# Four edge stages of a graph network end with their last store in flight; the carry reads its column from SBUF

## The chip, the cores and the metric

One NeuronCore of one Trainium2 chip runs the whole program in one launch. The metric is the device time of one execution in microseconds (us). The engines are named as in the profile: PE (TensorE), PEld (its weight loads), DVE (VectorE), ACT (ScalarE), POOL (GpSimd) and SP (SyncE); "SPq" and "POOLq" in a row are the queues from which an engine issues its transfers.

## The reference

A graph of 12,500 nodes and 212,500 edges, the edges sorted by destination, passes four layers; each adds its result to the nodes' 64 features and normalizes them.

```python
edge_index = jnp.stack([src, dst])
x = _layernorm(x + _L0_gnn_ref(x, src, dst))                     # segment_sum(x[src] * w, dst)
x = _layernorm(x + _L1_gnn_ref(x, edge_index, edge_attr_16, ...)) # softmax over the edges of a node, weighted sum
x = _layernorm(x + _L2_gnn_ref(x, edge_index, ...))              # segment_sum(x[src], dst) @ W, batch norm, relu
x = _layernorm(x + _L3_gnn_ref(x, node_vec1, src, dst, edge_weight1, edge_attr_64, ...))  # softmax again, keys and values from edges
```

So each layer gathers rows of a node table by `src` and sums (or soft-maxes) them over runs of equal `dst`.

## The kernel before, in words

The edges are laid out over 128 partitions: partition p holds 1,664 consecutive edges (`COLS`), in 26 chunks (`CHUNKS`) of 64 (`STEP`). Each layer is an edge stage, a carry and a node stage.

**The edge stage** (`first_phase`, `attention_phase`, `sum_phase`, `transformer_phase`) gathers the source rows chunk by chunk, mostly by indirect transfers that POOL issues (L339, L1242, L724), and DVE runs scans along each partition (L352, L818) that restart where `dst` changes. After each chunk SP stores the running sums to a DRAM table: `run_sum` with 64 numbers an edge in the two sum stages, `run_softmax` with 72 in the two softmax stages (64 sums, 4 sums of weights, 4 maxima). In the sum stages the last chunk is not scanned but added column by column (`add_columns`, L371), and stored in three pieces of 32, 24 and 8 columns (`store_ring`, L385). In the softmax stages the last store is that of a whole chunk, 2,304 KB (L1220, L1756). SP then waits for all stores and the stage's block ends: all engines meet at a barrier, POOL clears the stage's semaphores (`Memory.clear`, L79), and all meet again (L80).

**The carry** (`carry_phase`, one after each edge stage) mends the node whose edges run across a partition's border. SP fetches the last column of the table into `end` (L856). POOL gathers into `row`, for each partition, the table row in which its first run of edges ends (L860, row numbers in `fixrow`, anywhere in the table). DVE puts `end` into `both` (L876, in the softmax stages L851 and L852 too), PE turns it (L933), DVE scans over the 128 partitions (L899 or L887 and L896), PE turns the result back (L937), DVE combines it with `row` (L918, or L905 to L916 with ACT's two exponentials) and POOL scatters `row` back into the table (L865). L905 and L918 are the first DVE instructions that wait for `row`. The blocks' instructions start with DVE's L872, L873 and L874, which need nothing.

**The node stage** gathers one table row per node (`gather_nodes`, L952), normalizes, and writes the next table.

Nothing is scheduled automatically: each engine's instructions stand in the order of the code, and every dependence is a semaphore wait written by hand. `g` holds the tiles that live through the whole program. Names in the profile: `first_`, `edges_`, `carry_`, `nodes_` are the stages' tiles, `g_` those of `g`.

Of the kernel before, what the change touches and what calls it, by code (L numbers as in the profile page):

```python
# [23 lines left out]
U32 = mybir.dt.uint32  # L24
U8 = mybir.dt.uint8
ALU = mybir.AluOpType
# [347 lines left out]


def store_ring(sp, ring, rows, store, s_scan, s_column, s_out, fetch):


    for ch in range(CHUNKS - 1):
        sp.wait_ge(s_scan, ch + 1)  # L380
        sp.dma_start(store[:, ch * STEP:(ch + 1) * STEP, :], rows[:, ch % ring, :, :]).then_inc(s_out[ch % ring], 16)
        fetch(ch)
    for a, b in ((0, STEP // 2), (STEP // 2, STEP - TAIL), (STEP - TAIL, STEP)):
        sp.wait_ge(s_column, b)
        sp.dma_start(store[:, (CHUNKS - 1) * STEP + a:(CHUNKS - 1) * STEP + b, :], rows[:, (CHUNKS - 1) % ring, a:b, :]  # L385
                     ).then_inc(s_out[(CHUNKS - 1) % ring], 16)
    for k in range(ring):
        sp.wait_ge(s_out[k], 16 * (len(range(k, CHUNKS, ring)) + (2 if k == (CHUNKS - 1) % ring else 0)))


def first_phase(nc, io, g, dram):
    with ExitStack() as stack:
# [25 lines left out]
        def _(sp):  # L418
# [47 lines left out]

            store_ring(sp, RING, rows, store, s_scan, s_column, s_out, fetch)

# [260 lines left out]
def sum_phase(nc, io, g, dram, tag, table, extra):  # L729
    with ExitStack() as stack:  # L730
# [15 lines left out]
        @block.sync  # L746
        def _(sp):
            sp.dma_start(src[:, 0:STEP], io["src"][:, 0:STEP]).then_inc(s_first, 16)
            sp.dma_start(src[:, STEP:COLS], io["src"][:, STEP:COLS]).then_inc(s_src, 16)
            sp.dma_start(near[:, :], dram["offset_sum"].unsqueeze(0)).then_inc(s_near, 16)  # L750
            sp.wait_ge(s_near, 16)

            def fetch(ch):

                n = ch + RING3 - 1
                if n < CHUNKS - 1:
                    k = n % RING3
                    if n >= RING3:
                        sp.wait_ge(s_out[k], 16 * (n // RING3))
                        sp.wait_ge(s_saved, n - RING3 + 1)  # L760
                    for i in range(by_sp(3, n)):
                        sp_column(sp, nc, near[:, number_row(n, i):number_row(n, i + 1)], rows[:, k, STEP - 1 - i, :], table, s_by_sp[k])

            for ch in range(1 - RING3, 0):
                fetch(ch)
            store_ring(sp, RING3, rows, store, s_scan, s_column, s_out, fetch)

# [54 lines left out]

def carry_phase(nc, g, dram, tag, softmax):

# [4 lines left out]
    with ExitStack() as stack:  # L829
        m = Memory(nc, stack, tag)  # L830
        end = m.sb("end", [P, width])
        row = m.sb("row", [P, width])
# [8 lines left out]
        ps = m.ps("ps", [P, 512])  # L841
        s_end, s_row, s_dve, s_pe, s_act, s_fixed = (m.sem("end_in"), m.sem("row_in"), m.sem("dve"), m.sem("pe"),
                                                     m.sem("act"), m.sem("fixed"))
        s_turned, s_ready, s_exp, s_mend = m.sem("turned"), m.sem("ready"), m.sem("exp"), m.sem("mend")
# [8 lines left out]

        @block.sync
        def _(sp):
            sp.dma_start(end[:, :], table.rearrange("(p j) f -> p j f", p=P)[:, COLS - 1, :]).then_inc(s_end, 16)  # L856

        @block.gpsimd
        def _(pool):
            pool.indirect_dma_start(out=row[:, :], out_offset=None, in_=table[:, :],  # L860
                                    in_offset=bass.IndirectOffsetOnAxis(ap=g["fixrow"][:, :], axis=0)
# [8 lines left out]
        def _(dve):  # L870
# [3 lines left out]
            step(nc.vector.tensor_copy(both[:, 2, :], g["through"][:, :].to_broadcast([P, sums])))  # L874
            dve.wait_ge(s_end, 16)
            step(nc.vector.tensor_copy(both[:, 0, :], end[:, 0:sums]))  # L876
# [27 lines left out]
            if softmax:  # L904
                step(nc.vector.tensor_copy(back[:, :, :], ps[:, 0:2 * sums].rearrange("p (n f) -> p n f", n=2)))  # L905
                widen(step, rpk, row[:, SUMS:SROW])

                step(nc.vector.tensor_scalar(end[:, 0:1], g["keep"][:, 0:1], BIG, -BIG, ALU.mult, ALU.add))
                step(nc.vector.tensor_scalar(back[:, 1, :], back[:, 1, :], end[:, 0:1], None, ALU.add))
                step(nc.vector.tensor_tensor(efac[:, 1, :], back[:, 1, :], rpk[:, :], ALU.max))  # L910
# [259 lines left out]
def attention_phase(nc, io, g, dram):  # L1170
    with ExitStack() as stack:
# [24 lines left out]
        def _(sp):  # L1196
# [19 lines left out]
            for ch in range(CHUNKS):  # L1216
                h = ch % 2

                sp.wait_ge(s_scan, ch + 3)
                sp.dma_start(store[:, ch * STEP:(ch + 1) * STEP, :], run[:, h, 1:STEP + 1, :]).then_inc(s_out[h], 16)  # L1220
                if ch < CHUNKS - 2:
                    sp.dma_start(attr[:, h, :, :], io["e16"][:, (ch + 2) * 8:(ch + 3) * 8, :]).then_inc(s_attr[h], 16)
                fetch(ch + RING2 - 1)
            for h in range(2):
                sp.wait_ge(s_out[h], 16 + 16 * (CHUNKS // 2))

# [20 lines left out]
        def _(dve):  # L1247
# [49 lines left out]
            for ch in range(CHUNKS):  # L1297
                chunk(ch // 2, ch % 2)

        @block.scalar  # L1300
# [378 lines left out]
def transformer_phase(nc, io, g, dram):  # L1679
# [4 lines left out]
    with ExitStack() as stack:  # L1684
# [32 lines left out]
        def _(sp):  # L1717
# [24 lines left out]
            def chunk(c, h, last):  # L1742
# [12 lines left out]
                sp.wait_ge(s_scan, ch + 2)  # L1755
                sp.dma_start(store[:, ds(ch * STEP, STEP), :], run[:, h, 1:STEP + 1, :]).then_inc(s_out[h], 16)  # L1756

            every_chunk(chunk)
            for h in range(2):
                sp.wait_ge(s_out[h], 16 + 16 * (CHUNKS // 2))  # L1760

# [14 lines left out]
        def _(dve):  # L1776
# [106 lines left out]
            for head_ in range(HEADS):  # L1883
                last = sum_scans(1, head_)
            last.then_inc(s_scan, 1)

        @block.scalar
# [153 lines left out]
def program(nc, io, out):  # L2041
# [9 lines left out]
    with ExitStack() as stack:  # L2051
# [6 lines left out]
                 has=m.sb("has", [P, BLKS]), lastrow=m.sb("lastrow", [P, BLKS], U32),  # L2058
                 firstrow=m.sb("firstrow", [P, BLKS], U32), root_in=m.sb("root_in", [P, BLKS]))
        first_phase(nc, io, g, dram)  # L2060
        carry_phase(nc, g, dram, "carry1", False)
        first_nodes_phase(nc, io, g, dram)
        attention_phase(nc, io, g, dram)
        carry_phase(nc, g, dram, "carry2", True)
        attention_nodes_phase(nc, io, g, dram)
        sum_phase(nc, io, g, dram, "edges3", dram["x2"], network_extra)
        carry_phase(nc, g, dram, "carry3", False)
        batchnorm_phase(nc, io, g, dram)
        transformer_phase(nc, io, g, dram)
        carry_phase(nc, g, dram, "carry4", True)  # L2070
        result_phase(nc, io, g, dram, out)
# [66 lines left out]
```

## Time and profile before

| | |
|---|---|
| median of 3 runs | 9201.39 us (9200.03 to 9203.79) |
| profiled execution | 9196.41 us, its span 9194.6 us |
| POOL, DVE, PE busy | 73%, 53%, 34% of the span |
| transfers | 413,941 packets, 949.30 MB, 103 GB/s on average |
| seams between edge stage and carry | at about 2052, 4359, 6559 and 8975 us of the span |

Times of the trace are counted from the start of the span. A timeline row gives the start, the duration (of a merged group from its first start to its last end), the engine, the line and the operation with its tiles, and in square brackets how long the engine sat idle before it and what it was waiting for. The page's shares are averages over stages with different limits; what the change is worth is read from the seams.

### The profile page before, as it was taken

How to read it: one execution, taken by the hardware profiler on the slowest of the kernel's cores; microseconds unless marked ns; L12 is line 12 of the kernel's file. 1: busy time of each engine (PE TensorE's matmuls, PEld its weight loads, DVE VectorE, ACT ScalarE, POOL GpSimd, SP SyncE). 2: the span in 40 equal slices, each digit the busy share in tenths (PEclk: the TensorE clock that was granted, in tenths of full speed). 3: DMA queues.
4: the chain of work that ended last, by engine and by line, in shares of the span. 5: the costliest groups of instructions: out<-in, count | busy, mean ns of one | idle time of the engine just before them, and what ended most of it. 6: DMA issues, size and time to landing. Idle time of an engine off the chain costs nothing. (4 is left out here: it accounts for less than half of the span.)

```text
span 9194.6 us, 108931 instructions
## 1 busy us (share of the span) xinstructions
PE 3134.8 (34%) x14951; PEld 2026.8 (22%) x14951; DVE 4893.3 (53%) x13905; ACT 860.0 (9%) x1678; POOL 6757.9 (73%) x7064
## 2 busy tenths in 40 slices
PE   5532221001000000000154555444135666666661
PEld 4422111001000000000011111111024545545541
DVE  9999665222233333333512222222259999999984
ACT  5300000000000000000122222112010000000000
POOL 7777777777777777776677777777757777777764
PEclk9999999996555555555576677666567666767775
DMA  1234434351233232322234333434143444443331
GB/s 48 69 128 126 124 100 127 106 197 55 51 71 80 62 71 71 79 62 73 89 101 127 110 101 110 119 110 119 59 112 133 143 143 143 143 143 130 132 106 55
DMA packets 413941, 949.30 MB, mean 103 GB/s; under 512 B 190546, under 2 KB 211458, under 8 KB 385871
## 3 DMA queue, kind: packets, MB, share of 16 engines
q0 software_dynamic: 225760, 239.45, 11.9%
q1 hardware_dynamic: 95699, 359.10, 11.8%
q10 hardware_dynamic: 91806, 344.51, 11.1%
q14 instruction: 591, 4.84, 0.2%
q8 instruction: 85, 1.39, 0.1%
HBM read 503.73 MB, written 438.76 MB: 103 GB/s over the span
## 5 line engine op out<-in xcount | busy, mean ns | idle before, releaser
L724 POOL DMA_INDIRECT edges_rows<-table,edges_idx x1632 | 1541.5, 945 | 501.3 <-issue 497.1
L339 POOL DMA_INDIRECT edges_rows<-x,edges_src x1608 | 1517.4, 944 | 514.5 <-issue 490.4
L1242 POOL DMA_INDIRECT edges_rows<-table,edges_src x1602 | 1515.4, 946 | 489.4 <-issue 488.8
L339 POOL DMA_INDIRECT first_rows<-table,first_src x1301 | 1250.2, 961 | 397.1 <-issue 397.1
L352 DVE TENSOR_TENSOR_SCAN edges_rows<-edges_keep,edges_last,edges_rows 128x64 f32<-128x64 f32 x1536 | 373.9, 327 | 1463.6 <-DMA edges_rows<-x,edges_src 1463.6
L818 DVE TENSOR_TENSOR_SCAN edges_at<-edges_factors,edges_at 128x64 f32<-128x64 f32 x3432 | 844.2, 325 | 0.0
L1337 PE MATMUL edges_score<-edges_w_edge,edges_attr 128*128 128x32 f32 x416 | 94.0, 402 | 1924.7 <-DMA edges_attr<-in_e 1924.7
L160 PE MATMUL first_count<-first_oh_lo,first_oh_hi 128*98 128x128 bf16 x3328 | 404.2, 315 | 784.9 <-DVE first_oh_lo L134 784.9
L1935 PE MATMUL edges_turned<-g_ident,edges_rows 128*128 128x128 f32 x1664 | 513.4, 400 | 389.3 <-DMA edges_rows<-table,edges_idx 298.9
L352 DVE TENSOR_TENSOR_SCAN first_rows<-first_flags,first_last,first_rows 128x64 f32<-128x64 f32 x1536 | 373.9, 327 | 498.5 <-issue 180.6
L1491 PE MATMUL edges_pre<-edges_hid,edges_fc 128*128 128x512 f32 x416 | 361.8, 966 | 789.9 <-ACT edges_hid L1445 789.8
L1274 DVE TENSOR_TENSOR edges_delta<-edges_rows,edges_at 128x256 f32<-128x256 f32 x26 | 11.2, 431 | 1094.4 <-issue 1016.6
L160 PEld LDWEIGHTS first_count<-first_oh_lo,first_oh_hi 128*98 128x98 bf16 x3328 | 360.4, 202 | 828.8 <-DVE first_oh_lo L134 828.8
L1950 PE MATMUL edges_keys<-edges_w_kv,edges_weight 128*128 128x128 f32 x1664 | 414.5, 338 | 335.6 <-DVE edges_weight L1833 331.4
L1337 PEld LDWEIGHTS edges_score<-edges_w_edge,edges_attr 128*128 128x128 f32 x416 | 90.6, 331 | 1928.1 <-DMA edges_attr<-in_e 1808.1
L1938 PE MATMUL edges_turned<-g_ident,edges_at 128*64 128x128 f32 x3328 | 462.2, 366 | 0.0
L1935 PEld LDWEIGHTS edges_turned<-g_ident,edges_rows 128*128 128x128 f32 x1664 | 329.4, 248 | 565.8 <-DMA edges_rows<-table,edges_idx 314.5
L818 DVE TENSOR_TENSOR_SCAN edges_run<-edges_factors,edges_run 128x64 f32<-128x64 f32 x1728 | 428.4, 327 | 0.0
L818 DVE TENSOR_TENSOR_SCAN edges_run<-edges_falls,edges_run,edges_rows 128x64 f32<-128x64 f32 x1664 | 411.7, 328 | 0.9
L134 DVE TENSOR_TENSOR first_oh_lo<-first_iota,first_flags 128x1408 bf16<-128x1408 bf16 (+1 forms) x208 | 404.9, 1947 | 0.0
L1950 PEld LDWEIGHTS edges_keys<-edges_w_kv,edges_weight 128*128 128x128 f32 x1664 | 317.2, 238 | 381.1 <-DVE edges_weight L1833 343.7
L1950 PE MATMUL edges_values<-edges_w_kv,edges_weight 128*128 128x128 f32 x1664 | 387.5, 322 | 0.0
(307 smaller groups left out, 6081.9 us busy)
## 6 DMA issues: line engine op xcount, KB each, us to landing
run_softmax<-edges_run SPq DMA_DIRECT2D x52, 2304.0 KB
at_dst<-first_zeros ACTq DMA_DIRECT2D x26, 4224.0 KB
edges_at<-at_dst ACTq DMA_DIRECT2D x26, 4224.0 KB
edges_rows<-table SPq DMA_DIRECT2D x4096, 0.3 KB
edges_rows<-table SPq DMA_DIRECT2D x4096, 0.2 KB
edges_rows<-x SPq DMA_DIRECT2D x3968, 0.2 KB
edges_rows<-table ACTq DMA_DIRECT2D x3840, 0.3 KB
edges_attr<-in_e ACTq DMA_DIRECT2D x26, 2048.0 KB
```

What stands on the lines that cost most here:

```text
L134: nc.vector.tensor_tensor(hist["oh_lo"][:, s, 0:own, :], hist["iota"][:, :].unsqueeze(1).to_broadcast([P, own, P]), bc(lo, P), ALU.is_equa ...
L160: last = nc.tensor.matmul(hist["count"][0:HI, c0:c0 + P], hist["oh_hi"][:, s, u, :], hist["oh_lo"][:, s, u, :], start=False, stop=False, s ...
L339: pool.indirect_dma_start(out=rows[:, k, u, :], out_offset=None, in_=table, in_offset=bass.IndirectOffsetOnAxis(ap=src[:, ch * STEP + u:ch ...
L352: last = nc.vector.tensor_tensor_scan(out=line, data0=keep, data1=line, initial=last_row[:, (ch - 1) % 2, f:f + 1] if ch else 0.0, op0=ALU ...
L724: pool.indirect_dma_start(out=rows[:, slot, u, 0:width], out_offset=None, in_=table, in_offset=bass.IndirectOffsetOnAxis(ap=idx[:, slot, u ...
L818: return nc.vector.tensor_tensor_scan(out=flat[:, ds(f + rw, STEP, rw)], data0=keep, data1=dflat[:, ds(df, STEP, dw)], initial=flat[:, ds( ...
L1242: pool.indirect_dma_start(out=rows[:, k, u, :], out_offset=None, in_=dram["table1"], in_offset=bass.IndirectOffsetOnAxis(ap=src[:, ch * ST ...
L1337: last = nc.tensor.matmul(score[:, h, k * 8 * HEADS:(k + 1) * 8 * HEADS], attr[:, h, k, :], w_edge[:, :], start=True, stop=True)
L1491: nc.tensor.matmul(pre[1][:, r % 2, :], w[1][:, :], hid[0][:, r % 2, :], start=True, stop=True).then_inc(s_mm[1], 1)
L1935: nc.tensor.matmul(out, rows[:, h, j:j + 2, :].rearrange("p a f -> p (a f)"), g["ident"][:, :], start=True, stop=False, skip_group_check=True)
L1938: last = nc.tensor.matmul(out[a * FEAT:(a + 1) * FEAT, :], at[:, h, 1 + j + a, FEAT:2 * FEAT], g["ident"][:, :], start=False, stop=a == 1, ...
L1950: last = nc.tensor.matmul(bank[:, i % 2, k * P:(k + 1) * P], weight[:, h, 4 * i + k, :], w_kv[:, part * P:(part + 1) * P], start=True, sto ...
```

## The change

The edge stages no longer wait for their last store. It counts on a semaphore of its own, `s_stored`, that lives through the whole program, and so does the new tile `g["end"]` (128 partitions x 72 numbers, 288 bytes each). DVE copies the last column of running sums from the edge stage's own tile into it, behind the last scan or add, and counts `s_end`. The carry has no SP block and no `end` tile: DVE reads `g["end"]`, POOL waits for `s_stored` ahead of its gather of `row`, and one number that had been kept in `end` gets a tile `mask`. As `g` now owns semaphores, they are cleared, with a barrier behind, at the end of the program.

```diff
@@ add_columns (sum stages, end) @@
+    dve.wait_ge(s_column, STEP)
+    nc.vector.tensor_copy(g["end"][:, 0:FEAT], rows[:, k, STEP - 1, :]).then_inc(g["s_end"], 1)
@@ store_ring @@
     for a, b in ((0, STEP // 2), (STEP // 2, STEP - TAIL), (STEP - TAIL, STEP)):
         sp.wait_ge(s_column, b)
         sp.dma_start(store[:, (CHUNKS - 1) * STEP + a:(CHUNKS - 1) * STEP + b, :], rows[:, (CHUNKS - 1) % ring, a:b, :]
-                     ).then_inc(s_out[(CHUNKS - 1) % ring], 16)
+                     ).then_inc(s_out[(CHUNKS - 1) % ring] if b < STEP else g["s_stored"], 16)
     for k in range(ring):
-        sp.wait_ge(s_out[k], 16 * (len(range(k, CHUNKS, ring)) + (2 if k == (CHUNKS - 1) % ring else 0)))
+        sp.wait_ge(s_out[k], 16 * (len(range(k, CHUNKS, ring)) + (1 if k == (CHUNKS - 1) % ring else 0)))
@@ carry_phase @@
-        end = m.sb("end", [P, width])
+        end = g["end"][:, 0:width]
+        mask = m.sb("mask", [P, 1])
...
-        @block.sync
-        def _(sp):
-            sp.dma_start(end[:, :], table.rearrange("(p j) f -> p j f", p=P)[:, COLS - 1, :]).then_inc(s_end, 16)
-
         @block.gpsimd
         def _(pool):
+            pool.wait_ge(g["s_stored"], 16 * stage)
             pool.indirect_dma_start(out=row[:, :], out_offset=None, in_=table[:, :],
...
-            dve.wait_ge(s_end, 16)
+            dve.wait_ge(g["s_end"], stage)
             step(nc.vector.tensor_copy(both[:, 0, :], end[:, 0:sums]))
@@ attention_phase (transformer_phase in the same way) @@
-                sp.dma_start(store[:, ch * STEP:(ch + 1) * STEP, :], run[:, h, 1:STEP + 1, :]).then_inc(s_out[h], 16)
+                sp.dma_start(store[:, ch * STEP:(ch + 1) * STEP, :], run[:, h, 1:STEP + 1, :]
+                             ).then_inc(s_out[h] if ch < CHUNKS - 1 else g["s_stored"], 16)
...
-                sp.wait_ge(s_out[h], 16 + 16 * (CHUNKS // 2))
+                sp.wait_ge(s_out[h], 16 + 16 * (CHUNKS // 2 - h))
...
+            dve.wait_ge(s_scan, CHUNKS + 2)
+            nc.vector.tensor_copy(g["end"][:, :], run[:, 1, STEP, :]).then_inc(g["s_end"], 1)
@@ program @@
+                 end=m.sb("end", [P, SROW]), s_stored=m.sem("last_stored"), s_end=m.sem("end_copied"))
```

On SP, from the last stores of the attention stage over the carry to the node stage's first load, the order before is (`carry_end` is the fetched column):

```order
L1220 DMA run_softmax<-edges_run 128x4608
L1222 DMA edges_attr<-in_e 128x1024
L1220 DMA run_softmax<-edges_run 128x4608 x2
L1171 UNCONDITIONAL_BRANCH
L854 UNCONDITIONAL_BRANCH
L856 DMA carry_end<-run_softmax 128x72
L829 UNCONDITIONAL_BRANCH
L1357 UNCONDITIONAL_BRANCH
L1359 DMA nodes_x<-x 128x6272
```

and with the change (the line numbers behind it are two or three higher):

```order
L1220 DMA run_softmax<-edges_run 128x4608
L1223 DMA edges_attr<-in_e 128x1024
L1220 DMA run_softmax<-edges_run 128x4608 x2
L1171 UNCONDITIONAL_BRANCH
L1360 UNCONDITIONAL_BRANCH
L1362 DMA nodes_x<-x 128x6272
```

SP's block in the carry is gone with its fetch; it only takes part in the barriers there.

On DVE, at the end of the third stage and in the carry behind it (a sum stage; `edges_rows` holds the chunk), the order before is:

```order
L371 SCALAR_TENSOR_TENSOR edges_rows<-edges_rows,g_keep 128x64 [waits first_table] x7
L730 UNCONDITIONAL_BRANCH
L869 UNCONDITIONAL_BRANCH [waits barrier_Pool_Activation_PE_DVE_SP_release]
L872 MEMSET carry_state 64x129
L873 MEMSET carry_peak 64x129 [waits first_x_in]
L874 COPY carry_both<-g_through 128x64 [waits first_x_in]
L876 COPY carry_both<-carry_end 128x64 [waits first_src_first_in,first_x_in]
```

and with the change:

```order
L371 SCALAR_TENSOR_TENSOR edges_rows<-edges_rows,g_keep 128x64 [waits first_table] x7
L375 COPY g_end<-edges_rows 128x64 [waits first_table]
L732 UNCONDITIONAL_BRANCH
L869 UNCONDITIONAL_BRANCH [waits barrier_Pool_Activation_PE_DVE_SP_release]
L872 MEMSET carry_state 64x129
L873 MEMSET carry_peak 64x129 [waits first_src_in]
L874 COPY carry_both<-g_through 128x64 [waits first_src_in]
L876 COPY carry_both<-g_end 128x64 [waits g_end_copied,first_src_in]
```

The copy L375 is new ahead of the branch that ends the block, and L876 reads `g_end` where it read `carry_end` before. Semaphore names other than those of `g` are those of the first stage that used the number.

On POOL, around the first carry, the order before is:

```order
L79 ISA [waits barrier_Pool_Activation_PE_DVE_SP_gather]
L858 UNCONDITIONAL_BRANCH [waits barrier_Pool_Activation_PE_DVE_SP_gather]
L860 DMA carry_row<-run_sum,g_fixrow 128x64
L865 DMA run_sum<-carry_row,g_fixrow 212992x64 [waits first_signs_made]
L829 UNCONDITIONAL_BRANCH [waits first_zeros]
```

and with the change (`g_last_stored` is `s_stored`):

```order
L79 ISA [waits barrier_Pool_Activation_PE_DVE_SP_gather]
L856 UNCONDITIONAL_BRANCH [waits barrier_Pool_Activation_PE_DVE_SP_gather]
L860 DMA carry_row<-run_sum,g_fixrow 128x64 [waits g_last_stored]
L865 DMA run_sum<-carry_row,g_fixrow 212992x64 [waits first_onehots_used]
L831 UNCONDITIONAL_BRANCH [waits first_constants]
```

L860 waited for nothing before; its place is unchanged, and only the scatter L865 stands behind it. L79 is the clear of semaphores; the program's end has it twice now instead of once.

## Rows read from the trace of the kernel before

**Rows 1.** The page: busy shares, one group of gathers, packets.
```profile
PE 3134.8 (34%) x14951; PEld 2026.8 (22%) x14951; DVE 4893.3 (53%) x13905; ACT 860.0 (9%) x1678; POOL 6757.9 (73%) x7064
...
DMA packets 413941, 949.30 MB, mean 103 GB/s; under 512 B 190546, under 2 KB 211458, under 8 KB 385871
...
L1242 POOL DMA_INDIRECT edges_rows<-table,edges_src x1602 | 1515.4, 946 | 489.4 <-issue 488.8
```

**Rows 2.** Timeline at the attention seam: start, duration, engine, line.
```profile
4358.57 0.33 SPq L1220 DMA_DIRECT2D run_softmax<-edges_run  x1
...
4366.60 0.17 DVE L872 MEMSET carry_state<- 68x129 f32 x1 [8.06 <-PEq L80]
...
4367.16 0.94 POOL L860 DMA_INDIRECT carry_row<-run_softmax,g_fixrow  x1 [36.72 <-SPq L829]
4368.35 0.20 DVE L876 COPY carry_both<-carry_end 128x68 f32<-128x68 f32 x1 [1.09 <-DMA carry_end<-run_softmax]
...
4374.86 0.30 DVE L905 COPY carry_back<-carry_ps 128x136 f32<-128x136 f32 x1 [0.58 <-PE carry_ps L937]
```

**Rows 3.** SP's waits there: who for what, total us, times, longest.
```profile
SPq L1225 <- DMA run_softmax<-edges_run: 6.5, 1, 6.5
```

**Rows 4.** Timeline at the transformer seam.
```profile
8957.79 0.20 DVE L1882 COPY edges_run<-edges_run 128x68 f32<-128x68 f32 x1
...
8974.59 0.32 SPq L1756 DMA_DIRECT2D run_softmax<-edges_run  x1
...
8990.86 0.30 DVE L905 COPY carry_back<-carry_ps 128x136 f32<-128x136 f32 x1 [0.58 <-PE carry_ps L937]
```

**Rows 5.** SP's waits at the transformer seam.
```profile
SPq L1760 <- DMA run_softmax<-edges_run: 6.5, 1, 6.5
```

**Rows 6.** Timeline at the first stage's seam.
```profile
2041.98 10.38 SPq L385 DMA_DIRECT2D run_sum<-first_rows  x2
...
2047.11 0.94 POOL L339 DMA_INDIRECT first_rows<-table,first_src  x1 [0.31 <-issue]
2049.49 2.53 DVE L371 SCALAR_TENSOR_TENSOR first_rows<-first_rows,g_keep 128x64 f32<-128x64 f32 x8 [7.53 <-DMA first_rows<-table,first_src]
2055.45 0.32 SPq L856 DMA_DIRECT2D carry_end<-run_sum  x1
...
2056.10 0.94 POOL L860 DMA_INDIRECT carry_row<-run_sum,g_fixrow  x1 [8.05 <-SPq L829]
2057.29 0.20 DVE L876 COPY carry_both<-carry_end 128x64 f32<-128x64 f32 x1 [1.09 <-DMA carry_end<-run_sum]
...
2059.92 0.28 DVE L918 SCALAR_TENSOR_TENSOR carry_row<-carry_ps,g_keep,carry_row 128x64 f32<-128x64 f32 x1 [0.46 <-PE carry_ps L937]
...
2063.47 0.34 SPq L1093 DMA_DIRECT2D nodes_w<-in_w_node  x1
```

**Rows 7.** SP's waits at the first stage's seam and in its carry.
```profile
SPq L829 <- PEq L829: 7.0, 1, 7.0
SPq L388 <- DMA run_sum<-first_rows: 1.5, 1, 1.5
```

**Rows 8.** SP's waits at the third stage's seam.
```profile
SPq L388 <- DMA run_sum<-edges_rows: 1.6, 1, 1.6
```

**Rows 9.** Timeline at the end of the program: SP's last issue.
```profile
9166.38 0.23 SPq L1983 DMA_DIRECT2D out<-nodes_x  x1
```

**Rows 10.** SP's waits in the last 35 us.
```profile
SPq L1956 <- DMA out<-nodes_x: 27.0, 1, 27.0
```

**Rows 11.** Timeline in the program's first microseconds.
```profile
6.69 1.03 DVE L168 CAST first_hi<-first_dst 128x1664 bf16<-128x1664 uint32 x1
7.08 1.82 POOL L339 DMA_INDIRECT first_rows<-in_x,first_src  x1 [0.30 <-issue]
```

**Rows 12.** The gathers of `start` at the two softmax stages' starts: landing.
```profile
DMA to landing us min/median/max: 5.5/7.1/8.7
```

**Rows 13.** SP's queue in the last 28.6 us: packets, MB, share of sixteen engines.
```profile
q1 hardware_dynamic: 202, 0.72, 6.1%
```

More of the change, by code:

```diff
@@ L373, in add_columns, with store_ring @@
                                        op0=ALU.mult, op1=ALU.add).then_inc(s_column, 1)
-def store_ring(sp, ring, rows, store, s_scan, s_column, s_out, fetch):
+    dve.wait_ge(s_column, STEP)
+    nc.vector.tensor_copy(g["end"][:, 0:FEAT], rows[:, k, STEP - 1, :]).then_inc(g["s_end"], 1)
+def store_ring(sp, g, ring, rows, store, s_scan, s_column, s_out, fetch):
     for ch in range(CHUNKS - 1):
@@ L465, in fetch @@
                     fetch_near(n)
-            store_ring(sp, RING, rows, store, s_scan, s_column, s_out, fetch)
+            store_ring(sp, g, RING, rows, store, s_scan, s_column, s_out, fetch)
         @block.gpsimd
@@ L765, in _ @@
                 fetch(ch)
-            store_ring(sp, RING3, rows, store, s_scan, s_column, s_out, fetch)
+            store_ring(sp, g, RING3, rows, store, s_scan, s_column, s_out, fetch)
         @block.gpsimd
@@ L820, in scan, with carry_phase @@
                                         op0=op0, op1=op1)
-def carry_phase(nc, g, dram, tag, softmax):
+def carry_phase(nc, g, dram, stage, softmax):
     table = dram["run_softmax" if softmax else "run_sum"]
@@ L829, in carry_phase @@
     with ExitStack() as stack:
-        m = Memory(nc, stack, tag)
-        end = m.sb("end", [P, width])
+        m = Memory(nc, stack, f"carry{stage}")
+        end = g["end"][:, 0:width]
+        mask = m.sb("mask", [P, 1])
         row = m.sb("row", [P, width])
@@ L841, in carry_phase @@
         ps = m.ps("ps", [P, 512])
-        s_end, s_row, s_dve, s_pe, s_act, s_fixed = (m.sem("end_in"), m.sem("row_in"), m.sem("dve"), m.sem("pe"),
-                                                     m.sem("act"), m.sem("fixed"))
+        s_row, s_dve, s_pe, s_act, s_fixed = (m.sem(n) for n in ("row_in", "dve", "pe", "act", "fixed"))
         s_turned, s_ready, s_exp, s_mend = m.sem("turned"), m.sem("ready"), m.sem("exp"), m.sem("mend")
@@ L906, in _ @@
                 widen(step, rpk, row[:, SUMS:SROW])
-                step(nc.vector.tensor_scalar(end[:, 0:1], g["keep"][:, 0:1], BIG, -BIG, ALU.mult, ALU.add))
-                step(nc.vector.tensor_scalar(back[:, 1, :], back[:, 1, :], end[:, 0:1], None, ALU.add))
+                step(nc.vector.tensor_scalar(mask[:, :], g["keep"][:, 0:1], BIG, -BIG, ALU.mult, ALU.add))
+                step(nc.vector.tensor_scalar(back[:, 1, :], back[:, 1, :], mask[:, :], None, ALU.add))
                 step(nc.vector.tensor_tensor(efac[:, 1, :], back[:, 1, :], rpk[:, :], ALU.max))
@@ L1755, in chunk @@
                 sp.wait_ge(s_scan, ch + 2)
-                sp.dma_start(store[:, ds(ch * STEP, STEP), :], run[:, h, 1:STEP + 1, :]).then_inc(s_out[h], 16)
+                sp.dma_start(store[:, ds(ch * STEP, STEP), :], run[:, h, 1:STEP + 1, :]
+                             ).then_inc(s_out[h] if ch < CHUNKS - 1 else g["s_stored"], 16)
             every_chunk(chunk)
             for h in range(2):
-                sp.wait_ge(s_out[h], 16 + 16 * (CHUNKS // 2))
+                sp.wait_ge(s_out[h], 16 + 16 * (CHUNKS // 2 - h))
         @block.gpsimd
@@ L1885, in _ @@
             last.then_inc(s_scan, 1)
+            dve.wait_ge(s_scan, CHUNKS + 1)
+            nc.vector.tensor_copy(g["end"][:, :], run[:, 1, STEP, :]).then_inc(g["s_end"], 1)
         @block.scalar
@@ L2058, in program @@
                  has=m.sb("has", [P, BLKS]), lastrow=m.sb("lastrow", [P, BLKS], U32),
-                 firstrow=m.sb("firstrow", [P, BLKS], U32), root_in=m.sb("root_in", [P, BLKS]))
+                 firstrow=m.sb("firstrow", [P, BLKS], U32), root_in=m.sb("root_in", [P, BLKS]),
+                 end=m.sb("end", [P, SROW]), s_stored=m.sem("last_stored"), s_end=m.sem("end_copied"))
         first_phase(nc, io, g, dram)
-        carry_phase(nc, g, dram, "carry1", False)
+        carry_phase(nc, g, dram, 1, False)
         first_nodes_phase(nc, io, g, dram)
         attention_phase(nc, io, g, dram)
-        carry_phase(nc, g, dram, "carry2", True)
+        carry_phase(nc, g, dram, 2, True)
         attention_nodes_phase(nc, io, g, dram)
         sum_phase(nc, io, g, dram, "edges3", dram["x2"], network_extra)
-        carry_phase(nc, g, dram, "carry3", False)
+        carry_phase(nc, g, dram, 3, False)
         batchnorm_phase(nc, io, g, dram)
         transformer_phase(nc, io, g, dram)
-        carry_phase(nc, g, dram, "carry4", True)
+        carry_phase(nc, g, dram, 4, True)
         result_phase(nc, io, g, dram, out)
```

## The prediction

> **What bounds the kernel now.** The page shows POOL busy for 73% of the span and DVE for 53%; a gather of POOL takes 946 ns and 0.30 us of issuing behind it [rows 1, 6]. The four edge stages are paced by those gathers or, in the last, by DVE, and the change touches none of that. It works at the four seams where an edge stage ends and the carry begins, and there no engine computes for several microseconds. So I read the timeline at each seam, then SP's own waits there, then how long a lone gather takes to land.
>
> At the attention seam [rows 2], DVE's last scan ends at 4358.54 (4366.60 less 8.06 of idle time). SP issues the 2,304 KB store at 4358.57 in 0.33, and then waits 6.5 us for it to land [rows 3]. DVE begins the carry at 4366.60, does two memsets and a copy, and idles 1.09 for the column that SP fetches, until 4368.35. The carry's arithmetic comes to L905 at 4374.86; L905 is the first instruction that also waits for `row`, which POOL gathered from 4367.16 and which is long there. The transformer seam repeats it: store issued at 8974.59, 6.5 us of waiting, L905 at 8990.86 [rows 4, 5].
>
> At the first stage's seam only 8 columns (256 KB) are left to store [rows 6]: DVE's last adds end at 2049.49 + 2.53 = 2052.02, SP's issue is over at 2041.98 + 10.38 = 2052.36, it waits 1.5 us for the landing [rows 7], and DVE reads the fetched column at 2057.29 after idling 1.09. The third stage waits 1.6 [rows 8].
>
> **What the change does to the seams.** Three things end: SP's wait for the last store, the fetch of the column, and its landing. Three begin: a copy of the column on DVE, POOL's wait for the store ahead of gathering `row`, and one more clear of semaphores with a barrier behind it at the program's very end.
>
> *The barrier.* SP now reaches it when its issue is over, so the carry starts earlier by what SP waited: 1.5 and 1.6 us in the sum stages, 6.5 in each softmax stage [rows 3, 5, 7, 8]. This needs DVE's copy not to be later than SP. A copy of 68 columns takes 0.20 us [rows 4]; it starts when SP's issue starts, since both wait for the same scans or adds, and the issue takes 0.33 [rows 2]. I take it at nothing, covered by that issue; without the cover it costs at most 0.20 x 4 = 0.8.
>
> *The column.* The copy is there before the barrier opens, so the idle time of 1.09 goes too, less the 0.03 or so that dependent DVE instructions lie apart anyway: 1.05 a seam [rows 2, 6].
>
> *The row.* It is now gathered after the store has landed. A quiet gather takes 2.38 us from its start on POOL to the DVE instruction that waits for it: 2047.11 to 2049.49 [rows 6]. Nothing is queued behind it on POOL but the scatter L865, which waits for DVE anyway.
>
> **Sum stages.** DVE's chain to L918 moves forward by 1.5 + 1.05 = 2.55 in the first stage, to 2059.92 - 2.55 = 2057.37. POOL's gather moves with the barrier from 2056.10 to 2054.60 (the store landed at 2052.36 + 1.5 = 2053.9, so its new wait is met), and `row` is there at 2056.98. That is 0.4 before it is needed: the chain decides, gain 2.55. In the third stage 1.6 + 1.05 = 2.65. Together 5.2.
>
> **Softmax stages.** The chain alone would move forward by 6.5 + 1.05 = 7.55, to 4367.31. But the store lands at 4358.90 + 6.5 = 4365.40, POOL starts then, and `row` is there at 4367.8. L905 starts there instead of at 4374.86: gain 7.05, and DVE waits about 0.5 for `row`, a wait that the trace of before does not have. In the transformer stage the store lands at 8974.91 + 6.5 = 8981.41, `row` at 8983.8, L905 was at 8990.86: gain 7.05. Together 14.1. Bounds: with a landing anywhere below 1.9 us the chain decides, 7.55 each, 1.0 more in all; the slow landings among the rivals below are the other end.
>
> **The end of the program.** SP's last wait begins when its last issue is over at 9166.61 and takes 27.0 us [rows 9, 10], so 1.0 us of the span is left behind it; that holds a barrier, a clear and a second barrier. The new clear and barrier are about half: 0.5 (bounds 0.3 and 1.0).
>
> **Sum:** 5.2 + 14.1 - 0.5 = 18.8, less 0.2 for a copy that may not be wholly covered: 18.6. The profiled execution took 9196.41 us for a span of 9194.6, 5.0 below the median of the runs; I take the gain off the median: 9201.4 - 18.6 = 9182.8. That is 0.20%, just at what a measurement of this kernel tells from no change (0.2% is 18.4 us), so the two outcomes share the chance.
>
> **Rivals.**
>
> *POOL is held up while DVE works (9185.7).* The row gather used to be issued while DVE idled; now DVE computes beside it. At the program's start a gather took 1.82 us while DVE ran casts and shifts [rows 11], though big loads were under way too. At 0.88 more, the softmax stages lose 2 x 0.88; in the sum stages 0.4 of it is slack and 2 x 0.5 is lost: 2.8 in all. Against it: where it would fall in the softmax stages (4365.4 to 4366.3) DVE runs products and a scan, and in the attention stage the gathers, beside a DVE full of scans, keep their 946 ns [rows 1]. The Trainium skill, "SBUF — State Buffer", section "Who interferes with whom", states that VectorE's copies and casts in their two-port modes lock GpSimd out of a shared port pair for the whole instruction, and that a product of two SBUF tensors contends only with GpSimd's reads. By that rule the gather is held by 0.2 us at most, beside the copy L876 of a sum stage and inside its slack, and the sum stays 18.6; by the row at the program's start it is 15.8.
>
> *The gather behind the store is slow (9194).* The lone gathers at the starts of the two softmax stages took 5.5 and 8.7 us to land, with the stages' first loads under way [rows 12]. At 5.5 the softmax stages gain 7.05 - 3.1 = 3.95 each and the sum stages nothing (2054.60 + 5.5 = 2060.1, later than 2059.92): 7.9 - 0.5 = 7.4. At 8.7 it would be 2 x 0.75 - 2 x 3.4 - 0.5, a loss of 5.8. Against both: because of the wait the store is out of the way when the gather starts.
>
> *The barrier doesn't open early (9197.7).* If an engine that ends its block holds until its transfers have landed, SP waits as before and only 4 x 1.05 - 0.5 = 3.7 is gained. The trace speaks against it: SP issued the fetch of the column at 2055.45, and its wait at the carry's closing barrier, 7.0 us, was over before its issue at 2063.47, so it had begun by 2056.47, while DVE got that data only at 2057.29 [rows 6, 7].
>
> *Slower: every transfer pays (9214).* The new 288-byte tile stands ahead of all others in SBUF, so each later tile moves by 288 = 256 + 32 bytes. Say this costs each of the 413,941 packets [rows 1] one 32-byte piece. A packet of 3,584 bytes takes 6.1% x 16 x 28.6 / 202 = 0.138 us [rows 13], 1.2 ns for 32 bytes; that makes 0.51 ms of engine time, 32 us on each of sixteen engines. If all of it lay on the path the kernel would be 32 - 18.6 = 13 us slower; it decides once 58% of it is exposed. Against it: the engines move 103 GB/s on average, and 2,304 KB in 6.5 us, over 350, when a store is alone, so most of it hides behind POOL's 1.25 us a gather. The Trainium skill, "DMA: Bandwidth & Descriptors", section "How a descriptor splits into AXI transactions", says that a descriptor off a 256-byte boundary pays for the bytes ahead of its start; no row here shows two alignments of one transfer.
>
> **How the numbers follow.** As worked out, 9182.8, with its own range 9179 to 9187: 0.74. POOL held up: 0.08. Slow gather: 0.07. Barrier as before: 0.07. Slower: 0.04. The first two cases lie in the range 9177 to 9192, which holds a little over 8 in 10; its low end is the chain deciding everywhere and the final clear at nothing (20.3 gained), with 4 us of scatter between runs, its high end a gather that lands 2 us late in every stage. Of the first case somewhat over half lies beyond 18.4 us gained: faster 0.46, same 0.49, slower 0.05.
>
> **What would show it in the changed profile.** No fetch by SP in the carry, and none of its 6.5 us waits ahead of the barrier; the carry's first memset 1.6 us behind the last scan in the softmax stages instead of 8.06; a wait of DVE at L905 for `row` of 0.3 to 0.7 us there, and none at L918 in the sum stages; POOL's L860 still 0.94 us long. From the last scan's end to L905: 16.3 us before in the attention stage, 9.3 after; from the last add's end to L918: 7.9 before in the first stage, 5.35 after. I am wrong if the memset stays 8 us behind the scan, if L905 waits for `row` over 1 us, or if the edge stages themselves change length by more than a few microseconds.

## The result

The changed kernel takes 9182.58 us, median of 20 runs (9178.62 to 9187.22), against 9201.94 of the kernel before, median of 20 (9198.31 to 9205.99): 19.4 us less, ratio 0.998 with a 95% interval of 0.9973 to 0.9986. The forecast was 9182.8. Timed a second time on another chip beside the same kernel before, the difference was 18.25 us (ratio 0.998, 0.9971 to 0.9989).

The profiled execution has a span of 9182.3 us. At the attention seam its timeline (start, duration, engine, line) answers to [rows 2]:

```profile
4357.13 0.33 DVE L820 TENSOR_TENSOR_SCAN edges_run<-edges_falls,edges_run,edges_delta 128x64 f32<-128x64 f32 x1
4357.48 0.33 SPq L1220 DMA_DIRECT2D run_softmax<-edges_run  x1
4357.49 0.20 DVE L1301 COPY g_end<-edges_run 128x72 f32<-128x72 f32 x1
4359.05 0.17 DVE L872 MEMSET carry_state<- 68x129 f32 x1 [1.36 <-PEq L80]
...
4359.73 0.20 DVE L876 COPY carry_both<-g_end 128x68 f32<-128x68 f32 x1
...
4364.61 0.94 POOL L860 DMA_INDIRECT carry_row<-run_softmax,g_fixrow  x1 [35.34 <-DMA run_softmax<-edges_run]
...
4367.13 0.30 DVE L905 COPY carry_back<-carry_ps 128x136 f32<-128x136 f32 x1 [1.47 <-DMA carry_row<-run_softmax,g_fixrow]
```

The carry starts 1.59 us behind the last scan's end instead of 8.05, and its first fourteen DVE instructions (to 4363.91) and PE's turning run while the store is under way. L905 comes at 9.67 us behind the scan instead of 16.31. What ends DVE's wait there is now the row and no longer PE. SP's waits in this window hold none for a transfer any more, where [rows 3] had 6.5 us; the barrier's is what is left:

```profile
SPq L1220 <- DVE edges_run L820: 77.3, 1, 77.3
SPq L831 <- PEq L831: 14.1, 1, 14.1
SPq L80 <- PEq L80: 0.8, 2, 0.5
```

At the first stage's seam, which answers to [rows 6], the row is gathered beside DVE's chain, and PE, not the row, ends the wait of L918:

```profile
2050.62 2.53 DVE L371 SCALAR_TENSOR_TENSOR first_rows<-first_rows,g_keep 128x64 f32<-128x64 f32 x8 [7.52 <-DMA first_rows<-table,first_src]
2053.19 0.19 DVE L375 COPY g_end<-first_rows 128x64 f32<-128x64 f32 x1
2055.20 0.17 DVE L872 MEMSET carry_state<- 64x129 f32 x1 [1.82 <-PEq L80]
...
2055.75 0.94 POOL L860 DMA_INDIRECT carry_row<-run_sum,g_fixrow  x1 [6.55 <-DMA run_sum<-first_rows]
...
2058.51 0.28 DVE L918 SCALAR_TENSOR_TENSOR carry_row<-carry_ps,g_keep,carry_row 128x64 f32<-128x64 f32 x1 [0.46 <-PE carry_ps L937]
2059.07 0.99 POOL L865 DMA_INDIRECT run_sum<-carry_row,g_fixrow  x1 [2.37 <-DVE carry_row L918]
```

A seam is best compared from the end of the edge stage's last scan or add to POOL's first gather of the node stage, since everything shifts together ahead of it. That gather at the first and the attention seam, before:

```profile
2064.14 0.97 POOL L952 DMA_INDIRECT nodes_acc<-run_sum,g_lastrow  x1 [2.67 <-POOLq L80]
...
4381.95 0.97 POOL L952 DMA_INDIRECT nodes_acc<-run_softmax,g_lastrow  x1 [2.69 <-PEq L1343]
```

and with the change:

```profile
2062.70 0.97 POOL L952 DMA_INDIRECT nodes_acc<-run_sum,g_lastrow  x1 [2.64 <-POOLq L80]
...
4374.18 0.97 POOL L952 DMA_INDIRECT nodes_acc<-run_softmax,g_lastrow  x1 [2.65 <-PEq L1346]
```

Read so from the timelines, in us:

| seam | before | after | gain | forecast |
|---|---|---|---|---|
| first stage (sum) | 12.12 | 9.55 | 2.57 | 2.55 |
| attention (softmax) | 23.40 | 16.72 | 6.68 | 7.05 |
| third stage (sum) | 11.78 | 9.20 | 2.58 | 2.65 |
| transformer (softmax) | 23.83 | 17.09 | 6.74 | 7.05 |
| sum | | | 18.57 | 19.3 |

How well such a reading repeats can be seen from profiles of other runs below. The seams with the change come back within 0.1 us of these. The seams before, read in the two experiments that leave them alone, are 12.39 and 12.23, 23.37 and 23.50, 11.77 and 11.80, 23.89 and 23.81. So a single gain is good to 0.3 us, and the sum lies between 18.5 and 18.9.

At the program's end the last wait for the output is 27.0 us as in [rows 10], and a wait of the added barrier stands behind it. First SP's last issue in the timeline of the changed kernel:

```profile
9153.76 0.23 SPq L1989 DMA_DIRECT2D out<-nodes_x  x1
```

and SP's waits in the last stretch (waits <- releaser: total us, count, longest):

```profile
SPq L1962 <- DMA out<-nodes_x: 27.0, 1, 27.0
SPq L80 <- ACTq L80: 0.4, 1, 0.4
SPq L80 <- PEq L80: 0.3, 1, 0.3
```

The wait is over at 9153.99 + 27.0 = 9180.99, 1.3 us before the span ends, against 1.0 before. So the seams and the end make 18.57 - 0.3 = 18.3 us. The two spans differ by less, 12.3 us, because the stretches between the seams were together some 6 us longer in the one profiled execution than in the other, 3.9 of it in the transformer stage with the node stage ahead of it. In a second profile of the changed kernel that stretch took 2403.78 us, in the first 2408.11, before 2404.20 (from POOL's first node gather to the last scan's end). The kernel before with one unused semaphore took 2407.36. So this is scatter between executions, and no mark of the change.

### The profile page after: what moved, and what is told of

Its sections match the earlier page's. It is cut to its first block and busy times, and to the rows that moved or that the text cites. A ratio compares the mean times of both kernels' runs of the same rounds, so it can differ in the third digit from the quotient of the medians.

```text
span 9182.3 us, 108943 instructions
## 1 busy us (share of the span) xinstructions
PE 3126.3 (34%) x14951; PEld 2020.9 (22%) x14951; DVE 4892.8 (53%) x13909; ACT 860.4 (9%) x1678; POOL 6761.5 (74%) x7064
## 3 DMA queue, kind: packets, MB, share of 16 engines
q8 instruction: 85, 1.39, 0.1%
```

## The experiments

**The copy alone.** Each edge stage waits for its last store again; the column still comes from the copy.

```diff
 # on the changed kernel, at the end of each edge stage's SP block (16, 32, 48, 64 by stage)
+    sp.wait_ge(g["s_stored"], 16 if ring == RING else 48)
```

> The changed kernel, but each edge stage's block again ends only when its last store has landed; the column still comes from the copy. Theory (two waits in series at each seam, the store's landing and the fetch of the column, and a third, the row gather, that limits what the softmax stages get): only the fetch is gone, 1.05 us a seam, less 0.35 at the program's end, so 3.9 us under the kernel before. L905 of the attention stage 15.3 us behind the last scan (before 16.3, with the whole change 9.7), L918 of the first stage 6.9 behind the last add (7.9, 5.35). Rival (the copy, not the early end, brings most, since the fetch itself had to queue behind the store's receipts): over 8 us.

Measured: 9193.06 against 9197.39 us, 4.3 under, ratio 0.9996 (0.9987 to 1.0005); the totals of this size can't be told from no change, the seams can: 1.06, 0.89, 1.01 and 0.85 us shorter, 3.8 in all. L905 comes 15.44 us behind the scan, L918 6.87 behind the add. The theory holds. The softmax seams are 0.16 and 0.20 short of 1.05, and the timeline shows where 0.17 of it goes: the last of the three copies out of `g_end` takes 0.34 us instead of 0.17 beside POOL's gather, at both softmax seams.

```profile
4366.55 0.94 POOL L861 DMA_INDIRECT carry_row<-run_softmax,g_fixrow  x1 [36.89 <-SPq L832]
4366.68 0.20 DVE L877 COPY carry_both<-g_end 128x68 f32<-128x68 f32 x1
4366.91 0.19 DVE L854 COPY carry_both<-g_end 128x64 f32<-128x64 f32 x1
4367.14 0.34 DVE L855 COPY carry_both<-g_end 128x4 f32<-128x4 f32 x1
```

**The early end alone.** The carry fetches the column from the table again, once the store has landed, and DVE's copies into `g["end"]` are left out (not shown in the excerpt).

```diff
+        @block.sync
+        def _(sp):
+            sp.wait_ge(g["s_stored"], 16 * stage)
+            sp.dma_start(end[:, :], table.rearrange("(p j) f -> p j f", p=P)[:, COLS - 1, :]).then_inc(s_end, 16)
...
-            dve.wait_ge(g["s_end"], stage)
+            dve.wait_ge(s_end, 16)
```

> The changed kernel, but the carry again fetches the last column from the table, in an SP block that first waits for the last store; the stage still ends early. Theory: the fetch starts at the store's landing instead of after landing plus barriers, and takes 1.84 us as before. Softmax stages: L876 about 9.0 us behind the last scan instead of 9.8, gain 0.8 to 1.1 each. Sum stages: gain 1.3 to 1.5 each. Less 0.35 at the end: 4.2 to 4.9 us under the kernel before, so that this and the copy alone add up to half of the 18 to 19 us of both together. Rival (each half brings its own share, and the shares add up): this one brings the rest, 14 us or more.

Measured: 9194.21 against 9197.39, 3.2 under, ratio 0.9995 (0.9986 to 1.0004). The total again can't be told from no change. The seams are 1.39, 1.00, 1.09 and 1.15 shorter, 4.6 in all and 4.3 with the end's 0.3 taken off, inside the 4.2 to 4.9 forecast; single seams miss their own bounds by a little (1.09 in the third stage, where 1.3 to 1.5 stood, and 1.15 in the transformer stage, where 0.8 to 1.1 stood). In its timeline at the attention seam the engines are through the barrier early, and then DVE stands 6.61 us for the fetch:

```profile
4359.82 0.17 DVE L876 MEMSET carry_state<- 68x129 f32 x1 [1.57 <-PEq L80]
...
4365.15 0.32 SPq L858 DMA_DIRECT2D carry_end<-run_softmax  x1
...
4367.09 0.20 DVE L880 COPY carry_both<-carry_end 128x68 f32<-128x68 f32 x1 [6.61 <-DMA carry_end<-run_softmax]
```

The two halves give 3.8 + 4.6 = 8.4 us at the seams, the whole 18.6. The other 10 belong to neither: only with both gone is there work to do beside the store. The rival of shares that add up is out.

**The shift of the tiles alone.** The kernel before, with an unused tile of 288 bytes behind the tiles of `g` and ahead of all the stages' tiles. That is also where the change has it: the tiles of `g` themselves don't move.

```diff
+                 pad=m.sb("pad", [P, SROW]))
```

> The kernel before with a 288-byte tile that nothing uses ahead of all later tiles in SBUF, so that their addresses move as in the change. Theory: no difference, within 3 us. Rival (each packet pays 32 bytes more, or the edge stages grow, as the changed profile's edge stages, together 6 us longer than those of the profile before, could suggest): 5 to 32 us slower, the transformer stage 4 us longer.

Measured: 9197.08 against 9197.39, ratio 1.0 (0.9991 to 1.0009). The interval is 8 us wide to either side, so a cost of a few microseconds isn't excluded; 32 us are. One of the eleven executions stands out with 9216.68 us, 15 above the next, and it is the profiled one: all four stretches between the seams are longer there, the transformer's with 2411.71 us (2404.20 before), as the rival would have it. But the other profiles with a tile in that place took between 2402.69 and 2408.11, and the one of the kernel before with an unused semaphore, where no tile is moved, took 2407.36. So the rival's 4 us in that stage are not shown; what made this one execution long stays open.

**The softmax seams alone.** The sum stages wait for their store and fetch the column as before.

```diff
@@ add_columns @@
-    dve.wait_ge(s_column, STEP)
-    nc.vector.tensor_copy(g["end"][:, 0:FEAT], rows[:, k, STEP - 1, :]).then_inc(g["s_end"], 1)
@@ store_ring, end @@
+    sp.wait_ge(g["s_stored"], 16 if ring == RING else 48)
@@ carry_phase @@
+        if not softmax:
+            @block.sync
+            def _(sp):
+                sp.dma_start(end[:, :], table.rearrange("(p j) f -> p j f", p=P)[:, COLS - 1, :]).then_inc(s_fetched, 16)
```

> The changed kernel with the change at the two softmax seams alone; the two sum stages again wait for their last store and fetch the column from the table. Theory (the seams are independent and add up): from the last work to the first gather of the nodes 12.1 and 11.8 us in the sum stages as before, 16.7 and 17.1 in the softmax stages as with the whole change; 13.2 us under the kernel before. Rival (what the change brings beyond the seams' sum comes from elsewhere, such as the order of transfers in the edge stages): the total stays at 18 to 19 us under, or the softmax seams change too.

Measured: 9184.14 against 9198.21, 14.1 under, ratio 0.9986 (0.9977 to 0.9995). Seams: 12.09 and 11.89 in the sum stages, 16.80 and 17.17 in the softmax stages, 13.2 us less at the seams, 12.9 with the 0.3 at the end, where 13.2 was forecast. Each seam is within 0.12 us of what it is with the others, and the two kinds add up.

**Four copies instead of one.** Only the fourth is read. Of this kernel and the next two one execution each was taken (9178.42, 9177.14 and 9200.26 us against 9198.21), so only their timelines are read.

```diff
-    nc.vector.tensor_copy(g["end"][:, 0:FEAT], rows[:, k, STEP - 1, :]).then_inc(g["s_end"], 1)
+    for i in range(4):
+        nc.vector.tensor_copy(g["copies"][:, i, 0:FEAT], rows[:, k, STEP - 1, :]).then_inc(g["s_end"], 1)
... (the two softmax stages in the same way)
```

> The changed kernel with the column copied four times over, into four tiles, of which the last is used: the cost of the copy with its cover taken away. Theory (the one copy is covered by SP's 0.33 us of issuing; beyond that DVE comes to the barrier last): the carry starts 0.3 to 0.5 us later at every seam (1.9 to 2.1 behind the last scan instead of 1.6). That moves the sum stages' scatter by the same, while in the softmax stages the scatter stays at 13.0 behind the last scan, since the row decides there. Rival (the copy was on the path before already): three more copies cost 0.6 to 0.7 at every seam. Rival to the row: the softmax scatters move as well.

The timeline of this kernel at the attention seam:

```profile
4356.72 0.33 DVE L821 TENSOR_TENSOR_SCAN edges_run<-edges_falls,edges_run,edges_delta 128x64 f32<-128x64 f32 x1
4357.08 0.33 SPq L1221 DMA_DIRECT2D run_softmax<-edges_run  x1
4357.09 0.52 DVE L1303 COPY g_copies<-edges_run 128x72 f32<-128x72 f32 x4
4358.64 0.17 DVE L873 MEMSET carry_state<- 68x129 f32 x1 [1.04 <-PEq L80]
```

A miss for the theory and for the rival: the four copies end at 4357.61, 0.2 us behind SP's issue, and the memset still comes 4358.64 - 4357.05 = 1.59 behind the scan. In the first stage it is 2.05 behind the last add, as with one copy. So DVE can come to the barrier 0.56 behind the scan and still not be the last. Who is the last isn't shown; it may be SP, whose issue isn't yet its arrival at the barrier. Since the carry didn't start later, this run says nothing on whether the softmax scatters would have moved.

**The row from elsewhere.** In the softmax stages POOL gathers from a finished table without waiting for the store; the mended rows hold wrong numbers.

```diff
-            pool.wait_ge(g["s_stored"], 16 * stage)
+            if not softmax:
+                pool.wait_ge(g["s_stored"], 16 * stage)
...
+            if softmax:
+                pool.wait_ge(g["s_stored"], 16 * stage)
             pool.wait_ge(s_mend, 1)
```

> The changed kernel, but in the softmax stages POOL gathers the row from another, long finished table without waiting for the last store; it waits for the store ahead of the scatter. The mended rows are then wrong numbers; the work is the same. Theory (the row is late by what lies between 8.8 and 9.65 us behind the last scan): L905 comes 8.75 behind the last scan instead of 9.65, 0.85 to 0.9 less at each softmax seam, and DVE waits there 0.6 us for PE alone. This is the most that anything about the row could still give. Rival (the store's traffic slows a gather beside it, or the barriers, so the wait gains nothing or less): L905 at 9.5 or later.

The timeline of this kernel at the attention seam, the gather now first and DVE's work beside it:

```profile
4357.25 0.94 POOL L861 DMA_INDIRECT carry_row<-table,g_dst  x1 [30.40 <-SPq L831]
4357.38 0.20 DVE L879 COPY carry_both<-g_end 128x68 f32<-128x68 f32 x1
4357.61 0.20 DVE L853 COPY carry_both<-g_end 128x64 f32<-128x64 f32 x1
4357.84 0.35 DVE L854 COPY carry_both<-g_end 128x4 f32<-128x4 f32 x1
...
4364.06 0.30 DVE L908 COPY carry_back<-carry_ps 128x136 f32<-128x136 f32 x1 [0.58 <-PE carry_ps L940]
```

The copy out of the turned result (L905 in the changed kernel, L908 here) comes 8.96 us behind the scan's end instead of 9.67: 0.7 of the 0.9 that DVE had waited for the row, with PE again what ends the wait. The forecast of 8.75 is missed by the rest, 0.18, which went to the same copy beside the gather, 0.35 instead of 0.17. At the scatter only 0.18 was left of the gain (12.91 instead of 13.09):

```profile
4366.98 0.23 DVE L919 TENSOR_TENSOR carry_row<-carry_row,carry_back 128x68 f32<-128x68 f32 x1
4368.01 0.98 POOL L868 DMA_INDIRECT run_softmax<-carry_row,g_fixrow  x1 [9.82 <-DVE carry_row L919]
```

POOL started 0.80 us behind DVE's last instruction instead of 0.28, and 0.81 at the transformer seam. What differs ahead of it is a second wait, for a store that lands 7.0 us after its issue in this kernel, so some 5 us earlier; that this wait costs the 0.5 is the likely reading, and no other run tests it.

**The clear at the end alone.** The kernel before with one unused semaphore owned by `g`.

```diff
+        m.sem("unused")
```

> The kernel before with one unused semaphore that the whole program owns, so that the end of the program has the second clear and barrier and nothing else changes. Theory: 0.2 to 0.4 us more behind the last wait for the output's store (1.0 us before, 1.3 in the changed kernel). Rival: nothing, the difference being scatter of the span's end; or 0.5 and more, as the forecast took it.

SP's last issues in the timeline of this kernel, two in one row:

```profile
9160.06 10.09 SPq L1983 DMA_DIRECT2D out<-nodes_x  x2
```

and SP's waits in its last stretch:

```profile
SPq L1956 <- DMA out<-nodes_x: 27.0, 1, 27.0
SPq L80 <- ACTq L80: 0.4, 1, 0.4
SPq L80 <- PEq L80: 0.3, 1, 0.3
```

The last wait is over at 9160.06 + 10.09 + 27.0 = 9197.15, 1.35 us before the span's end at 9198.5: 0.3 to 0.4 for the second clear and barrier.

**The row waited for later, the memsets beside PE, one clear.** A version that should beat the change.

```diff
-            step(nc.vector.memset(state[:, :], 0.0))
-            step(nc.vector.memset(peak[:, :], 0.0))
...
             nc.vector.tensor_copy(rpk[:, 0:1], both[:, 0, 0:1]).then_inc(s_ready, 1)
+            step(nc.vector.memset(state[:, :], 0.0))
+            step(nc.vector.memset(peak[:, :], 0.0))
...
             dve.wait_ge(s_turned, 2)
-            dve.wait_ge(s_row, 16)
... (the lines of L905, L908 and L909 stand here now, for the softmax stages)
+            dve.wait_ge(s_row, 16)
+            if softmax:
+                widen(step, rpk, row[:, SUMS:SROW])
@@ last node stage, and program @@
+        m.sems += g["owned"]
+        g["owned"], m.sems = m.sems, []
```

> The changed kernel with three edits in the carry: DVE waits for the row only behind L905, L908 and L909, which don't use it; the two memsets stand behind the copy that releases PE, beside its transposes; the two new semaphores are cleared with those of the last stage. Theory (in the softmax stages the row is what ends last, by 0.9 us; in the sum stages DVE's chain): 0.8 us less in each softmax stage from the first edit, 0.45 less in each sum stage from the second and nothing from it in the softmax stages, 0.3 less at the end: 2.8 us under the changed kernel, 21 under the kernel before. Rival (the chain, not the row, decides in the softmax stages): 0.45 less at every seam and nothing from the first edit, 2.1 us.

Measured: 9176.81 against 9197.39, 20.6 under, ratio 0.9977 (0.9968 to 0.9986). The seams are 0.31, 0.83, 0.22 and 0.72 us shorter than with the change. In the softmax stages the first edit gives what the wait for the row allowed. In the sum stages 0.45 was expected from the memsets and only 0.22 to 0.31 came: now the row ends last there too, as the timeline of the first stage's seam has it (at the program's end the second clear is gone, and the span ends 0.9 us behind the last wait instead of 1.3):

```profile
2057.98 0.28 DVE L919 SCALAR_TENSOR_TENSOR carry_row<-carry_ps,g_keep,carry_row 128x64 f32<-128x64 f32 x1 [0.58 <-DMA carry_row<-run_sum,g_fixrow]
```

**Both once more, on one chip.** The changed kernel:

> The changed kernel once more, beside the next one on one chip. Theory: 18.3 us under the kernel before (seams 18.6 less 0.3 at the end), the seams within 0.1 us of those already read. Rival (the 19.4 of the first timing holds a gain that the seams don't show): 19 or more again.

and the version with the row waited for later:

> The kernel e4_row_later once more, beside the changed kernel on one chip. Theory (its seams are 0.3, 0.8, 0.2 and 0.7 us shorter and its end 0.3): 2.3 to 2.4 us under the changed kernel, 20.6 to 20.7 under the kernel before. Rival (the gains at the seams are given back later): no difference from the changed kernel.

Measured: 9179.6 and 9179.06 against 9197.85 (ratios 0.998, 0.9971 to 0.9989, and 0.9979, 0.997 to 0.9988). The changed kernel is 18.25 under, as its seams say, though an interval of 8 us to either side doesn't exclude the rival's 19; its seams are 9.55, 16.73, 9.19 and 17.16. The other is 18.8 under, 0.5 better than the change and not 2.3, though its seams are again 0.32, 0.75, 0.24 and 0.88 shorter. The two medians lie within each other's scatter (9176.38 to 9183.69 and 9175.78 to 9180.32). So the rival, that the gains at the seams are given back, isn't excluded. That the later wait saves 2 us at the seams is shown; that it makes the kernel faster by that much isn't, and whether the edge stages give some of it back stays open.

## Why the prediction came out as it did

The mechanism is the one forecast, seam by seam. The engines pass the barrier early (1.59 us behind the scan against 1.6 forecast), SP's fetch and its 1.09 us are gone, the sum stages gain what DVE's chain gains (5.15 against 5.2), and the softmax stages are limited by the row. That an engine might hold until its transfers have landed is refuted by the memset at 4359.05, ahead of the store's end. Four terms were off in size, and they partly cancel:

- *The row of the softmax stages*, forecast to make DVE wait 0.5 us with up to 0.7 allowed, makes it wait 0.9 (0.8 in the transformer stage): the idle 1.47 in the row of L905, less the 0.58 for PE that [rows 2] has too. By the bracket of that row alone the limit of 1 us, set as a sign of being wrong, would be passed; by the row's own share it isn't, but closely. Two parts of the step were too small. "POOL starts then" is 0.3 late: the store was to land at 4357.48 + 0.33 + 6.5 = 4364.31, and L860 starts at 4364.61. POOL takes about as long wherever it waits for DVE: L918 ends at 2058.79, L865 starts at 2059.07. The kernel before does the same, so this could have been read ahead of time: L916 ended at 4378.00 and L865 started at 4378.28 (lines below). And the landing takes 2.52 and 2.44 us instead of 2.38. So 6.7 was gained at each softmax seam and not 7.05, 0.7 in all.

```profile
4377.77 0.23 DVE L916 TENSOR_TENSOR carry_row<-carry_row,carry_back 128x68 f32<-128x68 f32 x1
4378.28 0.98 POOL L865 DMA_INDIRECT run_softmax<-carry_row,g_fixrow  x1 [10.18 <-DVE carry_row L916]
```

- *The slack of the sum stages* was called 0.4. In the version with the memsets moved the row was used 5.05 us behind the last add, in the change at 5.36: it was 0.3. It sufficed.
- *The copy* was charged 0.2 and costs nothing that the seams show; even four are covered.
- *The program's end* was charged 0.5 and costs 0.3 to 0.4.

Seams and end thus sum to 18.3 where 18.6 was forecast, and the two timings, 19.4 and 18.25, lie around it. The agreement of the first median with the forecast to 0.2 us is luck beyond that: medians of the one kernel before lay between 9197.4 and 9201.9 on different chips. Another sign of being wrong was a change in length of the edge stages by more than a few microseconds. The first profile came near it with its 6 us in all; the second profile and the unchanged kernels' scatter of the same size take it back.

Of the rivals, the slow gather is out (2.4 to 2.5 us from POOL's start to DVE's next instruction, not 5.5), and so is a cost of 32 us for the shifted tiles. "POOL is held up while DVE works" is out in the direction it was put: L860 takes 0.94 us at all four seams, beside a copy of 64 columns in the first stage and beside products and a scan in the softmax stages. It exists the other way round: in the experiments with the gather beside the copies out of `g_end`, DVE's copy of 4 columns waits for POOL, not POOL for DVE. The Trainium skill, "SBUF — State Buffer", section "Who interferes with whom", says that between GpSimd and a VectorE instruction in a two-port mode whichever starts first holds the shared port pair for its whole instruction, and the other blocks. For one copy the run with the row from elsewhere agrees: the copy ends at 4358.19, and the gather does too (4357.25 + 0.94). The two copies ahead of it, beside the same gather, took their 0.20 as ever, which the rule would not give if they ran in such a mode; no run here shows the mode.

## What to carry to other kernels

When two waits stand one behind the other at a seam, removing either gives little (3.8 and 4.6 us at the seams here) and removing both gives the work that can then run beside the transfer (18.6): cost them together, and look for the next transfer that depends on the same landing, since it becomes the bound. Put the wait for that transfer behind every instruction that doesn't use it. Read such a change at the seams, from last work to next work, where single profiles repeat to 0.1 to 0.3 us, while whole executions scatter by several.

A store left in flight also needs its source left alone. Once the stage has ended, its tiles are free and the carry's tiles take their place, yet the store reads `run` or `rows` until it lands, 6.9 us after its issue. No wait in the code guards this. If the tiles lie one behind another in the order in which the code makes them, as the 288-byte shift assumes too, the carry's ten tiles, by their shapes about 6,100 bytes a partition in the softmax stages, stay inside what lies ahead of the stored tile: `src` with 6,656 bytes in the first three stages, and `idx`, `near` and the first part of `rows` in the transformer stage. Whoever adds a tile to the carry, or moves one in a stage, has to look at this again.

## What the runs showed of the hardware

- POOL starts an indirect transfer 0.28 us after the end of the DVE instruction whose semaphore it waits for, and 0.3 after the store's landing as worked out above. In the one kernel that had a second wait in front, long satisfied, it was 0.80 and 0.81.
- A DVE copy of 4 columns took 0.34 and 0.35 us instead of 0.17 when POOL's instruction for the indirect gather, started before it, was still under way; both ended together, at both softmax seams of both kernels.
- A second clear of semaphores with its barrier costs 0.3 to 0.4 us at the program's end (the span ends 1.31 and 1.35 us behind the last wait instead of 1.0).
- A 2,304 KB store lands 6.9 us after its issue, and 0.33 + 6.5 = 6.8 us in the kernel before by [rows 2] and [rows 3]: nearly the same whether the engines stand still or run the carry beside it. An engine barrier doesn't wait for it: the carry's first memset comes 1.59 us behind the scan. The changed kernel's row among the DMA issues has KB and us from issue to landing:

```profile
run_softmax<-edges_run SPq DMA_DIRECT2D x1, 2304.0 KB, 6.9
```
